# Fused cross-interaction kernel: a pair operand copied to PSUM by ScalarE, the sum over d in the ring of six banks, four rounded pair tiles, column tiles in the tail

## The chip, the cores and the metric

The kernel runs on one core of one Trainium2 chip. The metric is device time in microseconds (us), as the median of several executions. Engine names are those of the profile: PE is the matrix engine (PEld its weight loads), DVE the vector engine, ACT the scalar engine, POOL the GpSimd engine, SP the engine that issues most DMAs.

## The reference

A compressed interaction network with three layers over F = 39 fields, D = 16 and B = 1024 examples. All is fp32.

```python
x0 = xk = x                                    # [1024, 39, 16]
for idx, s in enumerate([128, 128, 128]):
    w = weights[idx].reshape(39, fields[idx], s)   # fields = [39, 128, 128]
    out = jnp.einsum('bid,bjd,ijs->bsd', x0, xk, w) + biases[idx][None, :, None]
    outs.append(out)
    xk = out
res = jnp.concatenate(outs[1:], axis=1)
return jnp.sum(res, axis=-1)                   # [1024, 256]
```

Only the second and third layers' outputs are returned, summed over d.

## The kernel before, in words

The 1024 x 16 (example, d) columns make N = 16384 columns. They are cut into 32 **chunks** of 512 columns, and each chunk into 4 **batches** of 128 columns.

**Layer 0** needs every unordered pair of fields. The pairs stand on partitions: six tiles of 128 pairs (`z`, t = 0 to 5) and a rest tile `zb` of 12 pairs (t = 6). A `z` tile is the product of two loaded operands, `xs` (one for each tile) and `xa` (one "form" for every two tiles), made on DVE at L564. The rest is made by DVE at L552 from two operands in `xb`. PE sums the tiles against `w0s` into the PSUM bank `o0_p`, one plain fp32 matmul of 512 columns for each tile (L690). Two tiles, t = 2 and 5 (`FINE`), are instead split into a rounded high part (`zfh`, ACT, L430) and the remainder (`zfl`, DVE, L581), and multiplied by three fp32r matmuls (L682 to L684). The rest goes the same way in one fp32r matmul with stacked rows (L675): ACT rounds it (`high_rest`, L423), POOL subtracts (`low_rest`, L345). ACT then rounds the finished sum of the chunk to `o0h` (L416), and DVE makes the remainder `o0l` (L571).

**Layer 1** computes, for each batch, ten **groups** of four fields (the last of three). A group is three matmuls (L718, L719, L720) into one bank of a **ring of six PSUM banks** `p`. Then each field's 128x128 piece is scaled by that field's x and added: groups 1, 3, 6 and 8 of a batch are read by ACT (L450, added by POOL), the other six by DVE (L599, a multiply-add for each field; field 0 is scaled by ACT, L438, to `t0`). PE may fill a bank again only when the engine that reads it is through, which is the wait in `consumed`. POOL adds the parts to `o1t`, ACT and POOL split it to `o1h` and `o1l`.

**The sum over d** (`g_sum`, L732 to L734) is three matmuls of 320 columns for batch b-2, issued after group 1 of batch b, into a bank of its own, `g_p`. ACT copies it to `gs` (`copy_g`, L475).

**Layer 2** runs over `gs` in three blocks of 40 batches, spread over slots of the chunks that follow them (`layer2`, L747, output in the ring's last bank while it is lent), and in a **tail** of 39 matmuls for the last 8 batches, 64 rows each (L774), which DVE adds to the bias (L662) before the last store.

A chunk has 40 **slots** (0 to 39), one for each group. All orders are written by hand as tables from slot to work: `DVE_PAIRS` says before which group DVE makes which `z` tile of the next chunk, `PE_PAIRS` when PE multiplies it, `ACT_FINE` and `DVE_FINE` when the rounded parts are made, `DVE_O0` = 35 when DVE makes `o0l`. Each engine runs its list in this order, and semaphores alone hold them together. `ring()` computes the bank of each group and its last user (`USER`).

Of the kernel before, what the change touches and what calls it, by code (L numbers as in the profile page):

```python
# [56 lines left out]
DVE_PAIRS = {slot: (n - 1) % NZ for n, slot in enumerate((0, 5, 7, 10, 15, 17, 20))}  # L57
PE_PAIRS = {slot + 8: t for slot, t in DVE_PAIRS.items() if t < NT}
PE_PAIRS.update({19: 2, 29: 5, 30: NT})
del PE_PAIRS[18], PE_PAIRS[28]  # L60
# [6 lines left out]
DVE_FIRST.update({24 + n: ((3, (n - 1) % NZ),) for n in range(NZ)})  # L67
PE_FIRST.update({27 + t: ((3, t),) for t in range(NZ)})
ACT_REST = (27, 2)
FINE = (2, 5)  # L70
ACT_FINE = {12: 2, 22: 5}
DVE_FINE = {14: 2, 24: 5}
# [4 lines left out]
ACT_WEIGHTS = {0: (3,), 1: (4, 5), 2: (6,), 3: (7,), 4: (8, 9)}  # L77
DVE_WEIGHTS = {2: 6, 5: 8}
# [59 lines left out]

def ring():

    bank, user, last, turn = [], [], {}, 0
    for g in range(NB * NQ):
        b = g // NQ
        if turn == RING - 1 and any(end <= b < end + 3 for end in ENDS):
            turn = 0
        bank.append(turn)
        user.append(last.get(turn))
        last[turn] = g
        turn = (turn + 1) % RING
    return bank, user  # L150
# [3 lines left out]
LENT = [max(g for g in range(end * NQ) if BANK[g] == RING - 1) for end in ENDS]  # L154


def cin_kernel(nc: bass.Bass, xp, xq, xr, xt, w0, b0, w1, b1, w2, b2, out, tail):
# [4 lines left out]
    with ctx:  # L162
# [47 lines left out]
        g_p = ctx.enter_context(nc.psum_tensor("g_p", [128, HB], f32))  # L210
# [123 lines left out]
        def _(pool):  # L334
# [62 lines left out]
        def _(act):  # L397
# [27 lines left out]
            def high_pairs(st, t):  # L425

                act.wait_ge(z_ready, made(st, t))
                if fined(st, t) > 1:
                    act.wait_ge(z_used, used(*last_fine(st, t)))
                act.activation(zfh[:, :], z[:, (st * NT + t) % ZR, :], ACT.Copy).then_inc(zfh_ready, 1)  # L430

            def scale_first(b):
# [5 lines left out]
                act.activation(t0[:, :], p_p[BANK[g]][:, 0:S], ACT.Copy, scale=xn[:, b // BPC % 2, b % BPC, 0:1])\  # L438
                   .then_inc(t0_ready, 1)

            def scale_group(b, q):
# [7 lines left out]
                for j, i in enumerate(fields_of(q)):  # L449
                    mul = act.activation(tm[:, k, S * j:S * j + S], p_p[BANK[g]][:, S * j:S * j + S], ACT.Copy,  # L450
# [18 lines left out]
            def copy_g(b):  # L469
# [5 lines left out]
                act.activation(gs[:, :, at:at + GB], g_p[:, 0:GB * FX].rearrange("p (b f) -> p f b", b=GB),  # L475
# [53 lines left out]
            copy_g(NB - 1)  # L529

        @block.vector
        def _(dve):
            def make_pairs(st, t):
# [5 lines left out]
                if c == 0 and t == (0 if st else 2):  # L539
                    dve.wait_ge(first_in[st], 64)  # L540
                if t == NT:
                    p = RK if c else REST
                    if c:
                        dve.wait_ge(xb_in, 16 * c)
                    if c == 1:
                        dve.wait_ge(z_used, used(LEAD, NT))
                    elif c:
                        dve.wait_ge(zr_ready, c - 1)
                    to, of = zb[0:p, a:e], [xb[0:p, k, a:e] for k in range(2)]
                    if c == 0:  # L550
                        to, of = to.rearrange("p (k s) -> p k s", s=S), [xb0[:, k, a // S:e // S, :] for k in range(2)]
                    dve.tensor_tensor(to, of[0], of[1], ALU.mult).then_inc(z_ready, 1)  # L552
# [11 lines left out]
                dve.tensor_tensor(z[:, v % ZR, 0:e - a], xs[:, t, a:e], xa[:, t // 2, a:e], ALU.mult)\  # L564
# [10 lines left out]
            def low_pairs(st, t):  # L575
# [3 lines left out]
                if n > 1:  # L579
                    dve.wait_ge(z_used, used(*last_fine(st, t)))  # L580
                dve.tensor_tensor(zfl[:, :], z[:, (st * NT + t) % ZR, :], zfh[:, :].bitcast(f32), ALU.subtract)\  # L581
                   .then_inc(zfl_ready, 1)

            def mac_group(b, q):
# [3 lines left out]
                for j, i in enumerate(fields_of(q)):  # L588
# [3 lines left out]
                    src, dst = p_p[BANK[g]][:, S * j:S * j + S], acc[:, b % 2, n % 2, :]  # L592
# [30 lines left out]
            for c in range(NCH):  # L623
                dve.wait_ge(xn_in[c % 2], (c // 2 + 1) * 16)
                for slot in range(SLOTS):
# [21 lines left out]
                    if q not in act_groups(b):  # L647
# [15 lines left out]
                                     op0=ALU.mult, op1=ALU.add).then_inc(tail_ready, 1)  # L663

        @block.tensor
        def _(pe):
            def layer0(st, t):
# [9 lines left out]
                if fine(st, t):  # L677
                    k = FINE.index(t)
# [10 lines left out]
                at, rows = (w0s[:, t, :], z[:, v % ZR, 0:e - a]) if t < NT else (w0s[0:REST, t, :], zb[0:REST, a:e])  # L689
                pe.matmul(o0_p[:, a:e], at, rows, start=(t == 0), stop=(t == NT)).then_inc(z_used, 1)  # L690

            def consumed(g):

                if g % NQ in act_groups(g // NQ):
                    pe.wait_ge(t_ready, taken(g))
                else:
                    pe.wait_ge(mac_done, macs(g))

            def group(b, q):
# [16 lines left out]
                dst = p_p[BANK[g]][:, 0:S * len(fields_of(q))]  # L716
# [5 lines left out]
            def g_sum(b):  # L722
# [48 lines left out]
            consumed(LENT[-1])  # L771
# [56 lines left out]
```

## Time and profile before

| | us |
|---|---|
| median of 3 runs | 1206.15 (1205.03 to 1207.42) |
| the profiled execution | 1203.93 |
| its span in the trace | 1202.1 |
| PE busy | 1177.0 (98%) |
| DVE busy | 1053.0 (88%) |
| POOL busy | 944.5 (79%) |
| ACT busy | 783.4 (65%) |

Busy time is the union of an engine's instructions. They overlap by some 0.07 us where they follow each other, so the spacing of the starts, and not the mean duration, says what one costs in a row of them. The mean granted TensorE clock over the span was 0.997.

### The profile page before, as it was taken

Reading aid. Unit: us, or ns where it says so; the run is one execution under the profiler, and the core shown is the slowest. Engines: PE = TensorE matmul, PEld = TensorE weight load, DVE = VectorE, ACT = ScalarE, POOL = GpSimd, SP = SyncE. Lnnn points to the kernel's source line nnn. Section 1 sums busy time; section 2 is a strip of 40 time slices with the busy share of each in tenths; the row PEclk is TensorE's granted clock in tenths of the full one; section 3 lists DMA queues with packets and bytes.
Section 4 is the critical chain, followed back from the end, with each engine's and each line's share of the span. In section 5 each row is a group of like instructions: output and inputs, shape, how many; then the busy total and the mean of one; then the engine's idle time right before and its main releaser. Section 6 shows DMA issues by size and latency. Waiting matters only on the chain.

```text
span 1202.1 us, 20288 instructions
## 1 busy us (share of the span) xinstructions
PE 1177.0 (98%) x5041; PEld 922.7 (77%) x5041; DVE 1053.0 (88%) x3169; ACT 783.4 (65%) x2601; POOL 944.5 (79%) x967
## 2 busy tenths in 40 slices
PE   5999999999999999999999999999999999999997
PEld 4677878777777778777777777787777777777787
DVE  5899999999998399999999998399999999999284
ACT  4477777767676277777676776277676677777173
POOL 5588888888887288888888888288888898888274
PEclk9999999999999999999999999999999999999999
DMA  7532252333322222222233221222222332221000
GB/s 209 174 107 70 79 174 73 90 92 98 98 87 54 62 72 87 83 78 88 91 97 97 93 72 49 87 64 79 89 79 90 95 98 95 70 73 60 12 6 3
DMA packets 97825, 101.50 MB, mean 84 GB/s; under 512 B 42980, under 2 KB 56900, under 8 KB 97580
## 3 DMA queue, kind: packets, MB, share of 16 engines
q1 hardware_dynamic: 96556, 99.15, 27.3%
q10 hardware_dynamic: 1152, 1.06, 0.3%
q8 instruction: 40, 0.66, 0.2%
q14 instruction: 77, 0.63, 0.2%
HBM read 93.88 MB, written 1.05 MB: 79 GB/s over the span
## 4 chain that ended last, share of the span: by engine, by line
PE 93%; DVE 5%; issue 1%; DMA 1%; ACT 1%; SPq 0%; DVEq 0%; ACTq 0%
PE p L718 23%; PE p L720 23%; PE p L719 23%; PE o_p L690 9%; PE p L747 5%; DVE acc L599 3%; PE g_p L732 1%; PE g_p L733 1%; PE g_p L734 1%; DVE z L564 1%; PE o_p L682 1%; PE o_p L684 1%; PE o_p L683 1%; PE p L774 1%; DMA gs<-w 1%
## 5 line engine op out<-in xcount | busy, mean ns | idle before, releaser
L599 DVE SCALAR_TENSOR_TENSOR acc<-p,xn,acc 128x128 f32<-128x128 f32 x2564 | 701.7, 338 | 91.8 <-PE p L720 89.2
L450 ACT ACTIVATE tm<-p,xn 128x128 f32<-128x128 f32 x2044 | 581.9, 368 | 206.8 <-PE p L720 205.8
L718 PE MATMUL p<-w1h,o0h 128*128 128x512 f32 (+1 forms) x1280 | 558.5, 436 | 6.9 <-DVE o0l L571 2.0
L720 PE MATMUL p<-w1h,o0l 128*128 128x512 f32 (+1 forms) x1280 | 499.3, 390 | 0.0
L719 PE MATMUL p<-w1l,o0h 128*128 128x512 f32 (+1 forms) x1280 | 498.8, 390 | 0.0
L381 POOL TENSOR_TENSOR su<-su,tm 128x512 f32<-128x512 f32 x255 | 352.6, 1383 | 86.7 <-issue 32.7
L718 PEld LDWEIGHTS p<-w1h,o0h 128*128 128x128 f32 x1280 | 241.6, 189 | 86.8 <-DVE acc L599 36.0
L719 PEld LDWEIGHTS p<-w1l,o0h 128*128 128x128 f32 x1280 | 241.8, 189 | 69.4 <-issue 29.9
L720 PEld LDWEIGHTS p<-w1h,o0l 128*128 128x128 f32 x1280 | 241.3, 189 | 51.5
L369 POOL TENSOR_TENSOR su<-tm 128x512 f32<-128x512 f32 x128 | 173.8, 1358 | 86.7 <-ACT tm L450 81.8
L564 DVE TENSOR_TENSOR z<-xs,xa 128x512 f32<-128x512 f32 (+2 forms) x204 | 209.1, 1029 | 0.6 <-DMA gs<-xr 0.4
L690 PE MATMUL o_p<-z,w0s 128*128 128x512 f32 (+2 forms) x288 | 139.3, 571 | 10.0 <-DVE z L564 9.9
L386 POOL TENSOR_TENSOR hs<-su 128x256 f32<-128x256 f32 x128 | 123.6, 966 | 10.0
L392 POOL TENSOR_TENSOR hs<-hs,acc 128x256 f32<-128x256 f32 x127 | 94.7, 746 | 15.0 <-DVE acc L599 5.4
L430 ACT ACTIVATE zfh<-z 128x512 fp32r<-128x512 f32 x60 | 37.9, 632 | 98.9 <-DVE z L564 98.9
L438 ACT ACTIVATE t<-p,xn 128x128 f32<-128x128 f32 x128 | 47.0, 368 | 77.6 <-PE p L720 74.8
L355 POOL TENSOR_TENSOR o1l<-o1t,o1h 128x128 fp32r<-128x128 f32 x127 | 74.6, 587 | 16.8
L690 PEld LDWEIGHTS o_p<-z,w0s 128*128 128x128 f32 x288 | 54.7, 198 | 24.3 <-DVE w0s L605 8.3
L747 PE MATMUL p<-gs,w2s 128*128 128x320 f32 x234 | 67.2, 434 | 2.3 <-ACT gs L475 2.3
L599 DVE SCALAR_TENSOR_TENSOR acc<-p,xn,b1row 128x128 f32<-128x128 f32 x128 | 43.7, 342 | 27.8 <-ACT t L438 26.9
L394 POOL TENSOR_TENSOR o1t<-hs 128x128 f32<-128x128 f32 x127 | 58.4, 460 | 10.0
L747 PEld LDWEIGHTS p<-gs,w2s 128*128 128x128 f32 x234 | 44.2, 190 | 19.9 <-ACT gs L475 3.6
(53 smaller groups left out, 727.9 us busy)
## 6 DMA issues: line engine op xcount, KB each, us to landing
xs<-xp SPq DMA_DIRECT2D x187, 256.0 KB, 3.5
xa<-xq SPq DMA_DIRECT2D x93, 256.0 KB, 2.7
xb<-xr SPq DMA_DIRECT2D x31, 304.0 KB
xd<-xe SPq DMA_DIRECT2D x256, 20.0 KB, 2.0
w2s<-w SPq DMA_DIRECT2D x1, 2496.0 KB, 9.3
xn<-xt SPq DMA_DIRECT2D x31, 78.0 KB, 1.8
gs<-w SPq DMA_DIRECT2D x9, 256.0 KB, 7.1
xs<-xp SPq DMA_DIRECT2D x1, 768.0 KB
```

The source lines that it names most:

```text
L369: pool.tensor_tensor(su[:, :], tm[:, 0, :], tm[:, 1, :], ALU.add).then_inc(pool_done, 1)
L381: pool.tensor_tensor(su[:, :], su[:, :], tm[:, k, :], ALU.add).then_inc(pool_done, 1)
L386: pool.tensor_tensor(hs[:, :, :].rearrange("p a s -> p (a s)"), su[:, 0:2 * S], su[:, 2 * S:4 * S], ALU.add).then_inc(pool_done, 1)
L392: pool.tensor_tensor(hs[:, :, :], hs[:, :, :], acc[:, b % 2, :, :], ALU.add).then_inc(pool_done, 1)
L450: mul = act.activation(tm[:, k, S * j:S * j + S], p_p[BANK[g]][:, S * j:S * j + S], ACT.Copy, scale=xn[:, b // BPC % 2, b % BPC, i:i + 1])
L564: dve.tensor_tensor(z[:, v % ZR, 0:e - a], xs[:, t, a:e], xa[:, t // 2, a:e], ALU.mult)\
L599: dve.scalar_tensor_tensor(out=dst, in0=src, scalar=xn[:, b // BPC % 2, b % BPC, i:i + 1], in1=dst if n >= 2 else t0[:, :] if n else b1row ...
L690: pe.matmul(o0_p[:, a:e], at, rows, start=(t == 0), stop=(t == NT)).then_inc(z_used, 1)
L718: pe.matmul(dst, high, wh, start=True, stop=False)
L719: pe.matmul(dst, high, wl, start=False, stop=False)
L720: pe.matmul(dst, low, wh, start=False, stop=True).then_inc(p_ready, 1)
L747: mm = pe.matmul(y2_p[:, 0:n], w2s[:, i, :], gs[:, i, 0:n], start=(i == 0), stop=(i == F - 1))
```

## The change

- **Operand in PSUM.** The bank `g_p` becomes `xa_p`. ACT copies each form of `xa` into it (`copy_form`, three for a chunk, at the slots of `ACT_FORMS`), and for the chunks from the third on DVE makes `z` from `xa_p` (PSUM) and `xs` (SBUF) instead of two SBUF tiles.
- **The sum over d in the ring.** `g_sum` takes its bank from the six of `p`. A batch now takes eleven turns of the ring instead of ten.
- **The rest as squares.** The pairs are dealt out anew, so that the rest tile holds products of a field with itself. One operand of it is loaded, and ACT squares it twice (76 and 12 partitions). DVE makes no `zb` any more except in the first chunk.
- **Four rounded tiles.** `FINE` is (1, 2, 4, 5), with two buffers of `zfh` and `zfl`.
- **New slots.** DVE makes t = 0 and 1 of the chunk after the next at slots 35 and 37 (`DVE_AHEAD`), and t = 2 to 5 of the next chunk at 4, 7, 14 and 17.
- **Tail.** The tail's matmuls alternate between output partitions 0 to 63 (even fields) and 64 to 127 (odd fields); ACT copies the odd half out and DVE adds it.
- **Start.** Three weight parts change engines or places in the order.

```diff
+DVE_AHEAD = {35: 0, 37: 1}
+DVE_PAIRS = {4: 2, 7: 3, 14: 4, 17: 5}
-FINE = (2, 5)
+FINE = (1, 2, 4, 5)
...
+def turns():
+
+    for b in range(NB):
+        for q in range(NQ):
+            yield "p", b * NQ + q, b
+            if q == PE_G and b >= 2:
+                yield "g", b - 2, b
+    yield "g", NB - 2, NB - 1
+    yield "g", NB - 1, NB - 1
...
-        g_p = ctx.enter_context(nc.psum_tensor("g_p", [128, HB], f32))
+        xa_p = ctx.enter_context(nc.psum_tensor("xa_p", [128, CH], f32))
...
-            for q in range(1, NW, 2):
+            for q in (1, 3, 5, 7, 8):
                 low_weights(pool, q)
...
-                act.wait_ge(z_ready, made(st, NT))
+                act.wait_ge(xb_in, 16 * c)
                 act.wait_ge(z_used, used(st - 1, NT))
-                act.activation(zr[:, :], zb[:, :], ACT.Copy).then_inc(zh_ready, 1)
+                act.activation(zr[:, :], xb[:, :], ACT.Square).then_inc(zh_ready, 1)
+                act.wait_ge(zh_ready, 2 * c - 1)
+                act.activation(xb[RL:RK, :], xb[RL:RK, :], ACT.Square).then_inc(zh_ready, 1)
+
+            def copy_form(st, k):
+
+                c = st - LEAD
+                act.wait_ge(xa_in[k], 16 * c)
+                if c > 2 or k:
+                    act.wait_ge(z_ready, made(st, 2 * k - 1) if k else made(st - 1, NT - 1))
+                act.activation(xa_p[:, :], xa[:, k, :], ACT.Copy).then_inc(xa_ready, 1)
...
-                dve.tensor_tensor(z[:, v % ZR, 0:e - a], xs[:, t, a:e], xa[:, t // 2, a:e], ALU.mult)\
+                of = xa[:, t // 2, a:e] if c < 2 else xa_p[:, :]
+                dve.tensor_tensor(z[:, v % ZR, 0:e - a], of, xs[:, t, a:e], ALU.mult)\
                    .then_inc(z_ready, 1)
...
+                    if slot in DVE_AHEAD and c + 2 < NCH:
+                        make_pairs(LEAD + c + 2, DVE_AHEAD[slot])
...
+            def place(what, n, b):
+
+                if USER[what, n] is not None:
+                    consumed(*USER[what, n])
...
-                dst = g_p[:, 0:GB * FX]
+                dst = place("g", b, min(b + 2, NB - 1))[:, 0:GB * FX]
...
             for i in range(F):
-                mm = pe.matmul(y2_p[0:TAIL, 0:S], gs[:, i, 0:TAIL], w2s[:, i, :], start=(i == 0), stop=(i == F - 1))
+                at = i % 2 * TAIL
+                mm = pe.matmul(y2_p[at:at + TAIL, 0:S], gs[:, i, 0:TAIL], w2s[:, i, :], start=(i < 2), stop=(i >= F - 2))
```

Where DVE's work stands at the end of a chunk and the start of the next, in the kernel before. `acc` is the multiply-add, and `acc<-p,xn,b1row` the first of a batch; the nine before `o0l` end slot 34.

```order
L599 SCALAR_TENSOR_TENSOR acc<-p,xn,b1row 128x128
L599 SCALAR_TENSOR_TENSOR acc<-p,xn,t 128x128
L599 SCALAR_TENSOR_TENSOR acc<-p,xn,acc 128x128 x9
L571 SCALAR_TENSOR_TENSOR o0l<-o_p,bias,o0h 128x512
L599 SCALAR_TENSOR_TENSOR acc<-p,xn,acc 128x128 x11
L552 TENSOR_TENSOR zb<-xb 76x512
```

The same place on DVE in the changed kernel:

```order
L628 SCALAR_TENSOR_TENSOR acc<-p,xn,acc 128x128 x9
L593 TENSOR_TENSOR z<-xa_p,xs 128x512
L600 SCALAR_TENSOR_TENSOR o0l<-o_p,bias,o0h 128x512
L628 SCALAR_TENSOR_TENSOR acc<-p,xn,acc 128x128 x4
L593 TENSOR_TENSOR z<-xa_p,xs 128x512
L628 SCALAR_TENSOR_TENSOR acc<-p,xn,acc 128x128 x7
L628 SCALAR_TENSOR_TENSOR acc<-p,xn,b1row 128x128
L628 SCALAR_TENSOR_TENSOR acc<-p,xn,t 128x128
L628 SCALAR_TENSOR_TENSOR acc<-p,xn,acc 128x128
L610 TENSOR_TENSOR zfl<-z,zfh 128x512
```

Two `z` tiles now stand ahead of the multiply-adds of slots 35 and 37, where one `o0l` stood alone; the rest tile after slot 39 is gone, and a `zfl` stands ahead of slot 2.

ACT at the start of a chunk, before (`t` is field 0 scaled, `tm` a group's fields, `zr` the rest, `gs` the copy of the sum over d):

```order
L450 ACTIVATE tm<-p,xn 128x128 x8
L438 ACTIVATE t<-p,xn 128x128
L450 ACTIVATE tm<-p,xn 128x128 x4
L423 ACTIVATE zr<-zb 76x512
L475 ACTIVATE gs<-g_p 128x40x8
```

And in the changed kernel:

```order
L477 ACTIVATE tm<-p,xn 128x128 x8
L457 ACTIVATE zfh<-z 128x512
L465 ACTIVATE t<-p,xn 128x128
L449 ACTIVATE xa_p<-xa 128x512
L477 ACTIVATE tm<-p,xn 128x128 x4
L439 ACTIVATE zr<-xb 76x512
L441 ACTIVATE xb<-xb 12x512
L502 ACTIVATE gs<-p 128x40x8
```

Three instructions of 512 columns are new before the fourth slot of a chunk: a rounding, a form's copy and the second square.

## Rows read from the trace of the kernel before

**Rows 1.** The page: busy times, and the chain that ended last.
```profile
PE 1177.0 (98%) x5041; PEld 922.7 (77%) x5041; DVE 1053.0 (88%) x3169; ACT 783.4 (65%) x2601; POOL 944.5 (79%) x967
PE 93%; DVE 5%; issue 1%; DMA 1%; ACT 1%; SPq 0%; DVEq 0%; ACTq 0%
```

**Rows 2.** Busy time in two stretches: an ordinary chunk, one with layer 2.
```profile
core 0: us, PE busy (x) PEld busy (x) DVE busy (x) ACT busy (x) POOL busy (x), PEclk, DMA share, GB/s
598.21:632.28 34.07, 34.07 (x148) 26.93 (x148) 32.70 (x100) 24.32 (x82) 29.54 (x31) 1.00 0.28 87
734.51:791.72 57.21, 55.82 (x227) 41.77 (x227) 32.63 (x100) 24.68 (x84) 28.32 (x31) 1.00 0.18 55
```

**Rows 3.** Timeline of PE: start us, us, line, tiles, count.
```profile
606.16 0.45 PE L718 MATMUL p<-w1h,o0h 128*128 128x512 f32 x1
606.45 0.40 PE L719 MATMUL p<-w1l,o0h 128*128 128x512 f32 x1
...
608.04 1.02 PE L690 MATMUL o_p<-z,w0s 128*128 128x512 f32 x2
608.50 0.80 PE L718 MATMUL p<-w1h,o0h 128*128 128x512 f32 x1
609.13 0.40 PE L719 MATMUL p<-w1l,o0h 128*128 128x512 f32 x1
...
613.94 0.40 PE L682 MATMUL o_p<-zfh,w0fh 128*128 128x512 f32 x1
...
614.62 0.34 PE L718 MATMUL p<-w1h,o0h 128*128 128x384 f32 x1
```

**Rows 4.** Timeline of DVE, slot 34 to the next chunk's start.
```profile
595.09 1.13 DVE L599 SCALAR_TENSOR_TENSOR acc<-p,xn,acc 128x128 f32<-128x128 f32 x4 [0.27 <-PE p L720]
596.20 0.75 DVE L571 SCALAR_TENSOR_TENSOR o0l<-o_p,bias,o0h 128x512 fp32r<-128x512 f32 x1
596.87 2.92 DVE L599 SCALAR_TENSOR_TENSOR acc<-p,xn,acc 128x128 f32<-128x128 f32 x11
599.71 1.38 DVE L552 TENSOR_TENSOR zb<-xb 76x512 f32<-76x512 f32 x1
```

**Rows 5.** Timeline of PE: group 2 of the next chunk begins.
```profile
600.04 0.39 PE L718 MATMUL p<-w1h,o0h 128*128 128x512 f32 x1
600.28 0.39 PE L719 MATMUL p<-w1l,o0h 128*128 128x512 f32 x1
```

**Rows 6.** Timeline of DVE before a late bank.
```profile
377.31 1.11 DVE L599 SCALAR_TENSOR_TENSOR acc<-p,xn,acc 128x128 f32<-128x128 f32 x4
```

**Rows 7.** Timeline of PE at that bank; brackets: idle before, and what ended it.
```profile
377.65 0.34 PE L720 MATMUL p<-w1h,o0l 128*128 128x384 f32 x1
378.48 0.50 PE L718 MATMUL p<-w1h,o0h 128*128 128x512 f32 x1 [0.49 <-DVE acc L599]
378.82 0.40 PE L719 MATMUL p<-w1l,o0h 128*128 128x512 f32 x1
```

**Rows 8.** Groups of instructions by form: busy us, mean ns, idle before.
```profile
L564 DVE TENSOR_TENSOR z<-xs,xa 128x512 f32<-128x512 f32 x186 | 202.3, 1088 | 0.0
L581 DVE TENSOR_TENSOR zfl<-z,zfh 128x512 fp32r<-128x512 f32 x60 | 45.2, 753 | 0.0
L571 DVE SCALAR_TENSOR_TENSOR o0l<-o_p,bias,o0h 128x512 fp32r<-128x512 f32 x31 | 23.3, 751 | 0.3 <-ACT o0h L416 0.3
L430 ACT ACTIVATE zfh<-z 128x512 fp32r<-128x512 f32 x60 | 37.9, 632 | 98.9 <-DVE z L564 98.9
L438 ACT ACTIVATE t<-p,xn 128x128 f32<-128x128 f32 x128 | 47.0, 368 | 77.6 <-PE p L720 74.8
```

**Rows 9.** Timeline of ACT: its four scales of slot 38.
```profile
597.95 1.14 ACT L450 ACTIVATE tm<-p,xn 128x128 f32<-128x128 f32 x4 [0.26 <-PE p L720]
```

**Rows 10.** Busy time in two stretches of the tail.
```profile
1189.00:1192.20 3.20, 3.00 (x14) 3.00 (x15) 0.00 (x0) 0.15 (x1) 0.00 (x0) 0.50 0.07 15
1192.20:1199.51 7.31, 7.20 (x66) 6.96 (x64) 0.00 (x0) 0.00 (x0) 0.00 (x0) 1.00 0.00 0
```

**Rows 11.** Timeline of DVE at the end.
```profile
1199.51 0.28 DVE L662 SCALAR_TENSOR_TENSOR y2t<-b2row,p 64x128 f32<-64x128 f32 x1 [11.60 <-PE p L774]
```

More of the change, by code:

```diff
@@ L55 @@
 ND = len(dve_fields(0))
[L57 to L60, printed above, removed]
+DVE_AHEAD = {35: 0, 37: 1}
+DVE_PAIRS = {4: 2, 7: 3, 14: 4, 17: 5}
+PE_PAIRS = {4: 0, 9: 1, 15: 2, 19: 3, 25: 4, 29: 5, 30: NT}
+ACT_FORMS = {1: 1, 11: 2, 24: 0}
 PE_G = 1
@@ L66 @@
 PE_FIRST.update({12 + t: ((2, t),) for t in range(NZ)})
[L67 removed]
+DVE_FIRST.update({25 + t: ((3, t),) for t in range(NT)})
 PE_FIRST.update({27 + t: ((3, t),) for t in range(NZ)})
 ACT_REST = (27, 2)
[L70 to L72 removed]
+FINE = (1, 2, 4, 5)
+ACT_FINE = {0: 1, 7: 2, 17: 4, 20: 5}
+DVE_FINE = {2: 1, 10: 2, 20: 4, 24: 5}
 SPLIT_FIRST = {10: 1, 19: 2}
@@ L136, in taken @@
     return b * len(ACT_GROUPS) + len([a for a in act_groups(b) if a <= q])
+def turns():
[6 more added lines that the diff above has]
+    yield "g", NB - 1, NB - 1
 def ring():
-    bank, user, last, turn = [], [], {}, 0
-    for g in range(NB * NQ):
-        b = g // NQ
+    bank, user, last, turn = {}, {}, {}, 0
+    for what, n, b in turns():
         if turn == RING - 1 and any(end <= b < end + 3 for end in ENDS):
             turn = 0
-        bank.append(turn)
-        user.append(last.get(turn))
-        last[turn] = g
+        bank[what, n] = turn
+        user[what, n] = last.get(turn)
+        last[turn] = (what, n, b)
         turn = (turn + 1) % RING
@@ L153 @@
 BANK, USER = ring()
-LENT = [max(g for g in range(end * NQ) if BANK[g] == RING - 1) for end in ENDS]
+LENT = [[(what, n, b) for what, n, b in turns() if b < end and BANK[what, n] == RING - 1][-1] for end in ENDS]
 def cin_kernel(nc: bass.Bass, xp, xq, xr, xt, w0, b0, w1, b1, w2, b2, out, tail):
@@ L182, in cin_kernel @@
         xs = sb("xs", [128, NT, CH])
-        xb = sb("xb", [RK, 2, CH])
+        xb = sb("xb", [RK, CH])
         z = sb("z", [128, ZR, CH])
-        zb = sb("zb", [RK, CH])
-        zfh = sb("zfh", [128, CH], f32r)
-        zfl = sb("zfl", [128, CH], f32r)
+        zfh = sb("zfh", [128, 2, CH], f32r)
+        zfl = sb("zfl", [128, 2, CH], f32r)
         w0fh = sb("w0fh", [128, len(FINE), S], f32r)
@@ L219, in cin_kernel @@
         ahead_in = sem("ahead_in")
+        xa_ready = sem("xa_ready")
+        rest_in = [sem(f"rest_in{k}") for k in range(LEAD + 1)]
         first_in = [sem(f"first_in{k}") for k in range(LEAD + 1)]
@@ L508, in _ @@
                         high_pairs(LEAD + c + 1, ACT_FINE[slot])
+                    if slot in ACT_FORMS or c == 0 and slot == 34:
+                        k = ACT_FORMS.get(slot, 0) if c else 0
+                        form = LEAD + c + 1 + (k == 0)
+                        if (c or slot == 34) and LEAD + 1 < form < LEAD + NCH:
+                            copy_form(form, k)
                     if slot == ACT_REST[c > 0] and c + 1 < NCH:
@@ L529, in _ @@
             copy_g(NB - 1)
+            act.wait_ge(y2_summed, len(ENDS))
+            act.activation(y2e[:, :], y2_p[TAIL:2 * TAIL, 0:S], ACT.Copy).then_inc(odd_ready, 1)
         @block.vector
@@ L539, in make_pairs @@
                 if c == 0 and t == (0 if st else 2):
-                    dve.wait_ge(first_in[st], 64)
+                    dve.wait_ge(first_in[st], 32)
                 if t == NT:
[L542 to L552, printed above, removed]
+                    dve.wait_ge(rest_in[st], 16)
+                    at = slice(a // S, e // S)
+                    dve.tensor_tensor(zb0[:, at, :], xb0[:, at, :], xb0[:, at, :], ALU.mult).then_inc(z_ready, 1)
                     return
@@ L681, in layer0 @@
                         pe.wait_ge(w0f_ready, len(FINE))
-                    pe.matmul(o0_p[:, a:e], w0fh[:, k, :], zfh[:, a:e], start=False, stop=False)
-                    pe.matmul(o0_p[:, a:e], w0fl[:, k, :], zfh[:, a:e], start=False, stop=False)
-                    pe.matmul(o0_p[:, a:e], w0fh[:, k, :], zfl[:, a:e], start=False, stop=False).then_inc(z_used, 1)
+                    pe.matmul(o0_p[:, a:e], w0fh[:, k, :], zfh[:, n, a:e], start=False, stop=False)
+                    pe.matmul(o0_p[:, a:e], w0fl[:, k, :], zfh[:, n, a:e], start=False, stop=False)
+                    pe.matmul(o0_p[:, a:e], w0fh[:, k, :], zfl[:, n, a:e], start=False, stop=False).then_inc(z_used, 1)
                     return
@@ L688, in layer0, with consumed @@
                     pe.wait_ge(o0l_ready, st)
[L689 to L695, printed above, removed]
-                else:
-                    pe.wait_ge(mac_done, macs(g))
+                at, rows = (w0s[:, t, :], z[:, v % ZR, 0:e - a]) if t < NT else (w0s[0:REST, t, :], zb0[:, a // S:e // S, :])
+                to = o0_p[:, a:e] if t < NT else o0_p[:, a:e].rearrange("p (k s) -> p k s", s=S)
+                pe.matmul(to, at, rows, start=(t == 0), stop=(t == NT)).then_inc(z_used, 1)
+            def consumed(what, n, b):
+                if what == "g":
+                    pe.wait_ge(g_ready, n + 1)
+                elif n % NQ in act_groups(b):
+                    pe.wait_ge(t_ready, taken(n))
+                else:
+                    pe.wait_ge(mac_done, macs(n))
+            def place(what, n, b):
+                if USER[what, n] is not None:
+                    consumed(*USER[what, n])
+                    k = len([end for end in ENDS if end <= b])
+                    if BANK[what, n] == RING - 1 and k and USER[what, n][2] < ENDS[k - 1]:
+                        pe.wait_ge(y2_ready, k)
+                return p_p[BANK[what, n]]
             def group(b, q):
@@ L790 @@
         for k in range(REP):
-            first[F * k:F * k + F, t], second[F * k:F * k + F, t] = f, (f + REP * t + k) % F
+            first[F * k:F * k + F, t], second[F * k:F * k + F, t] = f, (f + REP * t + k + 1) % F
         g = t // 2 * EXTRA + np.arange(EXTRA)
-        first[R3:, t], second[R3:, t] = g, (g + REP * NT + t % 2) % F
+        apart = np.where(np.isin((g + SHIFTS) % F, np.arange(FORMS * EXTRA, F)), SHIFTS, 0)
+        first[R3:, t], second[R3:, t] = g, (g + (apart if t % 2 else REP * NT + 1)) % F
     g = np.arange(FORMS * EXTRA, F)
+    g = np.concatenate([g, (g - SHIFTS) % F])
     for at in (0, RH, RL):
-        first[at:at + REST, NT] = np.concatenate([g, g])
-        second[at:at + REST, NT] = np.concatenate([(g + REP * NT) % F, (g + REP * NT + 1) % F])
+        first[at:at + REST, NT] = second[at:at + REST, NT] = g
         held[at:at + REST, NT] = True
-    rest = np.zeros((RK, 2, N), np.float32)
-    for k, of in enumerate((first, second)):
-        rest[held[:RK, NT], k] = by_field[of[:RK, NT][held[:RK, NT]]]
+    rest = np.zeros((RK, N), np.float32)
+    rest[held[:RK, NT]] = by_field[first[:RK, NT][held[:RK, NT]]]
     arrays = {
```

75 lines of the change are left out of this document (38 added, 37 removed).

## The prediction

> **What bounds the kernel now.** The page first: PE is busy for 98% of the span and holds 93% of the chain that ended last; DVE follows with 88% [rows 1]. Then the stretches: an ordinary chunk lasts 34.07 us with PE busy for all of it and DVE for 32.70 us; a chunk with layer 2 lasts 57.21 us, of which PE idles 1.4 [rows 2]. So the kernel is a full PE queue, with DVE only 4% behind it: a microsecond taken from PE comes off the end only if the engines that empty the ring still keep up. The timeline shows where they barely do. At 606.16 one group's first matmul is followed after 0.29 us by the second, against 0.23 us everywhere else [rows 3], and in a chunk with layer 2 a group waits outright for DVE [rows 7]. These two give the price of a late bank.
>
> **How late a bank may be.** DVE's last multiply-add ends at 377.31 + 1.11 = 378.42 [rows 6], the group's second matmul starts at 378.82 [rows 7]: 0.40 us from the bank being read to the second matmul. I use this 0.40 below, since it holds the semaphore and the weight load too.
>
> **Rounded tiles (gain on PE).** A plain tile starts at 608.04 and slows the group behind it, whose second matmul starts at 609.13; less that group's own first step of 0.23 a plain tile costs 0.86 us. A rounded one takes 613.94 to 614.62, 0.68 us [rows 3]. Two more tiles are rounded in each of 30 chunks: 60 x 0.18 = 10.8 us less on PE.
>
> **DVE's load.** It loses the rest tile (1.38 us a chunk, [rows 4]), gains two `zfl` of 0.75, and its six `z` change price. `z` from two SBUF tiles takes 1.09 us in the mean; the nearest instruction that reads PSUM and SBUF over 512 columns, `o0l`, takes 0.75 [rows 8] and costs 0.67 in a row, start to start (596.20 to 596.87, [rows 4]). I take 0.67 for the new `z`. Bounds: 1.02 (as before, less the overlap of 0.07) and, from below, 0.26, a multiply-add of 128 columns (2.92 us for eleven, [rows 4]). By the middle value DVE's chunk goes from 32.7 to about 32.7 - 1.3 + 1.4 - 6 x 0.35 = 30.7 us, against 33.7 that PE then needs. On average DVE gets air.
>
> That the price falls at all rests on POOL. The Trainium skill, page "SBUF — State Buffer", section "Who interferes with whom", says that a DVE instruction with two SBUF inputs contends with a GpSimd one that reads SBUF, and one with at most one such input does not. The 1.09 against 0.75 is what it would make of these rows, but `zfl`, with two SBUF inputs, takes 0.75 too [rows 8], which it would not; so the dear `z` stays a rival.
>
> **The ring (loss on PE).** This is the term that decides. The sum over d now takes a turn between groups 1 and 2, so the bank of slot 37 is wanted by group 2 of the next chunk, five groups on, where group 3 wanted it before. And the two `z` made ahead stand exactly before it (the order of DVE). In numbers of one chunk: DVE is idle before slot 34 (0.27 us, [rows 4]), so nothing of what follows can start earlier. Slots 35, 37 and 39 are the eleven multiply-adds from 596.87; the eighth ends at 596.87 + 8 x 0.26 + 0.07 = 599.02. Two `z` ahead of it make that 599.02 + 1.34 = 600.36. Group 2's second matmul then starts at 600.36 + 0.40 = 600.76, where it now starts at 600.28 [rows 5]: PE loses 0.48 us. Such a place comes in 30 chunks: +14.4 us. Slot 35, which gets one `z` ahead, has 0.9 us today (its bank is wanted six groups on) and keeps 0.2.
>
> **What that wait buys back.** After it DVE is 0.48 us less behind, and its backlog in slots 0 to 10 shrinks besides (before: rest tile and three `z` at about 1.1; now one `zfl` and two `z` of 0.67). So today's late banks go: 0.06 us in some 27 chunks, 1.6 us; and in each of three chunks with layer 2, 378.48 - 377.65 - 0.18 = 0.65 of waiting and 0.34 - 0.23 = 0.11 behind it [rows 7], 2.3 us together.
>
> **ACT.** Three forms, two more roundings and one more square, each of 512 columns, at 0.63 us (`zfh`, [rows 8]) are 3.8 us a chunk more on 24.3 of 34 us [rows 2]. The idle time covers them on average; the crowd is at the chunk's start. Slot 38's scales end at 599.09 [rows 9], `z` of t = 1 is there at 599.3, then the rounding to 599.9, `t0` (0.37, [rows 8]) to 600.2, the form to 600.8, group 1's scales to 601.9, two squares to 603.0 and the copy of the sum over d to 603.4. DVE wants `t0` at 601.1 (after slot 39), PE group 1's bank at 604.2, the sum's bank at 604.9. All are met by 0.9 us or more: cost 0. If that cover were gone by one rounding more, it would be lost at `t0`, some 0.3 us a chunk.
>
> **Other edits, no cost.** SP's loads: the next stage's operands are released at slots 37, 7 and 17 and wanted 10 slots or more later, with the DMA engines 28% busy [rows 2]. POOL keeps its list. Start: between -1 and +1 us; I take 0, as one part of the weights moves from a late DVE to POOL and four small splits are added beside it.
>
> **Tail.** 78 matmul instructions (two for each fp32 matmul): 14 in the 3.0 us in which the granted clock is 0.50 (1.2 GHz), after PE had idled for want of the last batch, and 64 in 7.2 us at full clock [rows 10], so 0.21 and 0.11 each. Running even and odd fields side by side halves both at best: 28 in the slow 3.0 us, 50 at 0.055 are 2.8, so 5.8 instead of 10.2. No row shows two tiles side by side; bounds 0 and 4.4, I take 4.1 because the instructions alternate in blocks of two. Behind it, ACT's copy (0.37, as `t0` [rows 8]) runs beside DVE's 0.28 [rows 11], then the addition, 0.28: +0.4. Net -3.7.
>
> Against the 4.1 speaks a rule of the Trainium skill, page "TensorE: Matmul & The Clock Gate", section "Part 3: Packing small matmuls": weight loads overlap matmuls in flight only where the row group differs, and here both tiles use all rows. The same section tells of a speedup of 2.38 for three column tiles. By the first the tail would gain nothing; that is the third rival.
>
> **Sum.** -10.8 + 14.4 - 1.6 - 2.3 - 3.7 = -4.0 us. Against the profiled execution, 1203.93, that is 1199.9; that execution lay 2.2 below the median of the runs, so I forecast 1206.15 - 4.0 = **1202.2 us**.
>
> **Rivals.**
> 1. *The bank of slot 37 is not late* (0.08). `z` would have to cost under 0.43 us. For it: nothing but that no row shows the form. Then -10.8 - 1.6 - 2.3 - 3.7 = -18.4, 1187.8 us.
> 2. *Slower: `z` stays as dear as it is* (0.14). If POOL or the longer multiply of two tensors and not the second SBUF port makes `z` cost 1.02, slot 37's bank is read at 601.06, and PE loses 0.48 + 0.70 = 1.18 us in each of 30 chunks, 21 more: 1223 us. It decides from 0.78 us a `z` on (2 x 0.11 x 30 = 6.4, which turns -4.0 into +2.4). Against it: the 0.75 of `o0l` in 31 of 31.
> 3. *Column tiles run one after the other* (0.18). All else as forecast, the tail +0.4: 1206.3 us, no change.
> 4. *Others* (0.10): an additional wait or one fewer of 0.2 us a chunk, 6 us either way.
>
> **Numbers.** The forecast's own case has 0.50, and by itself 1199.5 to 1205. This kernel's runs spread over 2.4 us, so 0.2% (2.4 us) is about what can be told from no change. Faster by more: 0.40 of the forecast's case, 0.08 and 0.05 of the others, 0.53. Within: 0.10 + 0.13 + 0.03 = 0.26. Slower: 0.14 + 0.05 + 0.02 = 0.21. The range leaves out rival 1 and most of rival 2: 1195 to 1211.
>
> **What would show it.** In the changed profile: an ordinary chunk of 34.1 us (34.07 - 0.36 - 0.06 + 0.48) with one wait of PE for DVE at its third group and no other; `z` with a mean of 0.75; a `zfh` that no longer waits long; PE's whole wait for DVE near 14 us; DVE's busy time down by some 60 us and ACT's up by some 110; the tail's matmuls in about 6 us. Wrong if that wait is missing or stands elsewhere, if `z` is over 0.85, or if the tail still takes 10 us.

## The result and the profile after

The changed kernel takes 1192.88 us (median of 4 runs, 1192.51 to 1194.11) against 1205.59 (1204.93 to 1207.42) of the kernel before: ratio 0.9894, 95% interval 0.9877 to 0.9911, 12.7 us less. The prediction said 1202.2 us, range 1195 to 1211. The direction was right; the gain was three times the forecast, and outside its range.

| | before | after |
|---|---|---|
| ordinary chunk | 34.07 | 33.97 |
| chunk with layer 2 | 57.21 to 57.25 | 55.28, 55.36, 55.80 |
| last group's end to the end of the span | 17.4 | 13.6 to 13.9 |
| ACT busy | 783.4 | 870.4 |
| DVE busy | 1053.0 | 1022.2 |

(us; the tail in two traces of the changed kernel.) The page after, where [rows 1] stood before, and the same two kinds of stretch as [rows 2]:

```profile
PE 1169.7 (98%) x5101; PEld 930.9 (78%) x5101; DVE 1022.2 (86%) x3201; ACT 870.4 (73%) x2785; POOL 905.3 (76%) x967
PE 95%; DVE 3%; DMA 1%; ACT 1%; issue 1%; SPq 0%; POOL 0%; DVEq 0%; ACTq 0%; POOLq 0%
```

```profile
core 0: us, PE busy (x) PEld busy (x) DVE busy (x) ACT busy (x) POOL busy (x), PEclk, DMA share, GB/s
596.32:630.29 33.97, 33.97 (x151) 27.34 (x150) 31.62 (x101) 27.17 (x89) 28.09 (x31) 1.00 0.28 82
732.23:787.59 55.36, 55.28 (x229) 42.04 (x228) 31.18 (x101) 27.70 (x90) 27.61 (x31) 1.00 0.19 54
1182.90:1186.10 3.20, 3.08 (x30) 3.08 (x32) 0.00 (x0) 0.07 (x1) 0.00 (x0) 0.51 0.05 10
1186.10:1189.34 3.24, 3.13 (x52) 2.89 (x48) 0.00 (x0) 0.07 (x1) 0.00 (x0) 0.96 0.00 0
```

The ordinary chunk lost only 0.10 us, each of the three chunks with layer 2 lost 1.4 to 2.0 of its 57.2. PE's idle time there was 57.21 - 55.82 = 1.39 us [rows 2] and is now 0.08. The last two stretches are the tail: 78 matmul instructions in 6.2 us instead of 10.2, 30 of them at the granted clock of 0.51 where there were 14 [rows 10].

**The late bank came, at the forecast place.** DVE and then PE at the start of the same kind of chunk, as in [rows 4] and [rows 5]:

```profile
593.19 1.13 DVE L628 SCALAR_TENSOR_TENSOR acc<-p,xn,acc 128x128 f32<-128x128 f32 x4 [0.27 <-PE p L761]
594.23 0.68 DVE L593 TENSOR_TENSOR z<-xa_p,xs 128x512 f32<-128x512 f32 x1
594.83 0.74 DVE L600 SCALAR_TENSOR_TENSOR o0l<-o_p,bias,o0h 128x512 fp32r<-128x512 f32 x1
595.49 1.12 DVE L628 SCALAR_TENSOR_TENSOR acc<-p,xn,acc 128x128 f32<-128x128 f32 x4
596.52 0.68 DVE L593 TENSOR_TENSOR z<-xa_p,xs 128x512 f32<-128x512 f32 x1
597.12 1.90 DVE L628 SCALAR_TENSOR_TENSOR acc<-p,xn,acc 128x128 f32<-128x128 f32 x7
...
599.70 1.13 DVE L610 TENSOR_TENSOR zfl<-z,zfh 128x512 fp32r<-128x512 f32 x1
```

```profile
598.00 0.31 PE L773 MATMUL p<-xd,o1l 128*128 128x320 f32 x1
598.29 0.50 PE L759 MATMUL p<-w1h,o0h 128*128 128x512 f32 x1
598.63 0.39 PE L760 MATMUL p<-w1l,o0h 128*128 128x512 f32 x1
```

The matmul at 598.29 should stand 0.15 us after the one at 598.00, and its successor 0.23 us behind it instead of 0.34: 0.25 us lost at the third group of an ordinary chunk. The forecast had 0.48. DVE needs 0.60 us for a `z` between its neighbours (594.23 to 594.83, 596.52 to 597.12), not 0.67.

**`z` from PSUM is free of POOL, and `zfl` now is not.** Extremes of the durations in ns, of the 180 `z` with a PSUM operand and of the 120 `zfl`:

```profile
L593 DVE TENSOR_TENSOR z<-xa_p,xs x180: 672/678/692, 63.2 to 1115.2; 128x512 f32<-128x512 f32 x180
L610 DVE TENSOR_TENSOR zfl<-z,zfh x120: 681/930/1786, 68.7 to 1136.8; 128x512 fp32r<-128x512 f32 x120
```

The prediction read the 0.75 us of `zfl` [rows 8] as a sign that two SBUF inputs do not contend with POOL. It was a matter of when `zfl` started. In the trace of the kernel before, it began 0.21 us before a short POOL instruction ended, and the next POOL instruction began 0.59 us after it:

```profile
714.08 0.46 POOL L394 TENSOR_TENSOR o1t<-hs 128x128 f32<-128x128 f32 x1
714.33 0.75 DVE L581 TENSOR_TENSOR zfl<-z,zfh 128x512 fp32r<-128x512 f32 x1
...
714.92 1.32 POOL L369 TENSOR_TENSOR su<-tm 128x512 f32<-128x512 f32 x1 [0.38 <-ACT tm L450]
```

In the changed kernel one starts behind a long POOL addition (the second of two; it began at 581.05 and took 1.29), and ends 0.55 us after that is over:

```profile
579.62 2.73 POOL L397 TENSOR_TENSOR su<-su,tm 128x512 f32<-128x512 f32 x2
...
581.17 1.72 DVE L610 TENSOR_TENSOR zfl<-z,zfh 128x512 fp32r<-128x512 f32 x1
```

The two traces give a rule for the duration. Of the 186 `z` of 512 columns in the kernel before, the 38 that began with POOL idle took 0.67 to 0.68 us; the other 148 took what the running POOL instruction had left, plus 0.54 to 0.55 us. Of its 60 `zfl`, 57 met a POOL instruction with 0.18 to 0.22 us left and took 0.73 to 0.77. In the changed kernel 112 of the 120 `zfl` took what POOL had left plus 0.55; seven found POOL idle (0.68) and one did not fit. So a `z` with both operands in SBUF is as cheap as the new one when POOL is idle, and its 1.09 us was waiting for POOL.

The Trainium skill, page "SBUF — State Buffer", section "Who interferes with whom", says that a DVE instruction with two SBUF inputs contends with a GpSimd instruction that reads SBUF, and that one with at most one SBUF input does not. Both traces agree: 0.67 to 0.69 us for the `z` from PSUM whatever POOL did, and the durations above for `z` and `zfl` with two SBUF inputs.

### The profile page after: what moved, and what is told of

Its sections match the earlier page's. It is cut to its first block, busy times and chain, and to the rows that moved or that the text cites. A ratio compares the mean times of both kernels' runs of the same rounds, so it can differ in the third digit from the quotient of the medians.

```text
span 1192.3 us, 20828 instructions
## 1 busy us (share of the span) xinstructions
PE 1169.7 (98%) x5101; PEld 930.9 (78%) x5101; DVE 1022.2 (86%) x3201; ACT 870.4 (73%) x2785; POOL 905.3 (76%) x967
## 4 chain that ended last, share of the span: by engine, by line
PE 95%; DVE 3%; DMA 1%; ACT 1%; issue 1%; SPq 0%; POOL 0%; DVEq 0%; ACTq 0%; POOLq 0%
PE p L759 24%; PE p L760 24%; PE p L761 24%; PE p L786 5%; PE o_p L725 5%; PE o_p L716 2%; PE o_p L717 2%; PE o_p L718 2%; PE p L771 2%; PE p L772 2%; PE p L773 2%; DVE acc L628 1%; DMA gs<-w 1%; DVE z L593 1%; PE o_p L709 1%
## 5 line engine op out<-in xcount | busy, mean ns | idle before, releaser
L759 PE MATMUL p<-w1h,o0h 128*128 128x512 f32 (+1 forms) x1280 | 535.8, 419 | 3.4 <-ACT o0h L432 1.8
L397 POOL TENSOR_TENSOR su<-su,tm 128x512 f32<-128x512 f32 x255 | 337.6, 1324 | 95.7 <-POOL o1l L371 27.3
L610 DVE TENSOR_TENSOR zfl<-z,zfh 128x512 fp32r<-128x512 f32 x120 | 132.2, 1102 | 0.0
L593 DVE TENSOR_TENSOR z<-xa_p,xs 128x512 f32<-128x512 f32 x180 | 122.3, 679 | 0.3 <-issue 0.3
L402 POOL TENSOR_TENSOR hs<-su 128x256 f32<-128x256 f32 x128 | 103.8, 811 | 10.0
L725 PE MATMUL o_p<-z,w0s 128*128 128x512 f32 (+2 forms) x168 | 77.4, 550 | 12.0 <-DVE z L593 12.0
L457 ACT ACTIVATE zfh<-z 128x512 fp32r<-128x512 f32 x120 | 78.2, 651 | 3.3 <-DVE z L593 0.5
L410 POOL TENSOR_TENSOR o1t<-hs 128x128 f32<-128x128 f32 x127 | 67.9, 535 | 9.9
L371 POOL TENSOR_TENSOR o1l<-o1t,o1h 128x128 fp32r<-128x128 f32 x127 | 58.9, 463 | 16.8
L487 ACT ACTIVATE o1h<-o1t 128x128 fp32r<-128x128 f32 x127 | 41.2, 324 | 33.3 <-POOL o1t L410 33.3
```

The source lines that it names most:

```text
L397: pool.tensor_tensor(su[:, :], su[:, :], tm[:, k, :], ALU.add).then_inc(pool_done, 1)
L402: pool.tensor_tensor(hs[:, :, :].rearrange("p a s -> p (a s)"), su[:, 0:2 * S], su[:, 2 * S:4 * S], ALU.add).then_inc(pool_done, 1)
L593: dve.tensor_tensor(z[:, v % ZR, 0:e - a], of, xs[:, t, a:e], ALU.mult)\
L610: dve.tensor_tensor(zfl[:, n % 2, :], z[:, (st * NT + t) % ZR, :], zfh[:, n % 2, :].bitcast(f32), ALU.subtract)\
L725: pe.matmul(to, at, rows, start=(t == 0), stop=(t == NT)).then_inc(z_used, 1)
L759: pe.matmul(dst, high, wh, start=True, stop=False)
```

## The experiments

Times are medians of 4 to 10 runs, ratios are to the kernel before on the same chip (1204.8 to 1205.0 us).

**Where the late bank comes from.** The changed kernel with the two `z` ahead at earlier slots:

```diff
-DVE_AHEAD = {35: 0, 37: 1}
+DVE_AHEAD = {29: 0, 32: 1}
```

> The changed kernel with the two z tiles made ahead at slots 29 and 32 instead of 35 and 37 (chunk 0 keeps its slots). Theory A, the bank of slot 37 is the one late bank of an ordinary chunk: the third group's wait of 0.25 us goes, a chunk falls from 33.97 to 33.72 us, the kernel from 1192.9 to about 1185.4 us (ratio to before 0.983). Theory B, DVE as a whole is short and the wait only moves to another bank: chunk stays within 0.05 us of 33.97, time within 2 us of 1192.9.

Measured 1185.97 us, ratio 0.9845 (0.9828 to 0.9862), 6.9 us less than the changed kernel. PE is busy for all of the chunk, and the late bank at the third group is gone:

```profile
592.17:625.90 33.73, 33.73 (x150) 27.34 (x150) 32.30 (x101) 27.05 (x88) 28.17 (x31) 1.00 0.28 83
727.10:782.14 55.04, 55.02 (x229) 42.11 (x228) 31.88 (x101) 27.58 (x90) 27.66 (x31) 1.00 0.19 54
```

Theory A holds: 33.97 to 33.73 (the three chunks with layer 2 lose 0.26, 0.33 and 0.77 us). DVE was busier than in the changed kernel (32.30 against 31.62 us), and PE did not wait: it was a matter of order, not of load.

**What the PSUM operand is worth.** Copies and waits stay, only DVE's operand goes back:

```diff
-                of = xa[:, t // 2, a:e] if c < 2 else xa_p[:, :]
+                of = xa[:, t // 2, a:e]
```

> The changed kernel, but DVE reads xa from SBUF although ACT still makes the PSUM copy and DVE still waits for it. Theory A, the PSUM operand frees z from POOL: z goes back from 0.68 to 1.0 us or more, the late bank at the third group costs 0.3 to 0.8 us more in each of 30 chunks, and others come: 1205 to 1218 us. Theory B, the copy is of no use and DVE's air hides z's price: 1191 to 1195 us.

Measured 1215.23 us, ratio 1.0086 (1.0071 to 1.0101): 22.4 us slower than the changed kernel, above the range's middle, and slower than the kernel before. An ordinary chunk takes 34.69 us, PE idles again:

```profile
606.64:641.33 34.69, 34.42 (x151) 27.23 (x150) 32.48 (x100) 27.05 (x89) 29.53 (x31) 1.00 0.26 81
```

The two `z` ahead, and the POOL instruction that the first of them meets:

```profile
604.04 1.29 POOL L385 TENSOR_TENSOR su<-tm 128x512 f32<-128x512 f32 x1 [0.89 <-ACT tm L477]
...
604.50 1.37 DVE L593 TENSOR_TENSOR z<-xa,xs 128x512 f32<-128x512 f32 x1
...
607.49 0.68 DVE L593 TENSOR_TENSOR z<-xa,xs 128x512 f32<-128x512 f32 x1
```

So the rest of the change stands on this one operand. The prediction's rival with a dear `z` had priced it at 21 us. That the price fits is partly luck: the rival had both `z` at 1.02, while here one takes 1.37 beside POOL and the other 0.68, and PE's delay is spread over the first three groups. The expectation of 1.0 us or more for `z` missed too; the mean was 0.89.

**What the column tiles are worth.** The changed kernel with the old tail:

```diff
-                at = i % 2 * TAIL
-                mm = pe.matmul(y2_p[at:at + TAIL, 0:S], gs[:, i, 0:TAIL], w2s[:, i, :], start=(i < 2), stop=(i >= F - 2))
+                mm = pe.matmul(y2_p[0:TAIL, 0:S], gs[:, i, 0:TAIL], w2s[:, i, :], start=(i == 0), stop=(i == F - 1))
```

> The changed kernel with the tail of the kernel before (all 39 matmuls to output partitions 0 to 63, no copy by ACT, no addition). Theory A, the column tiles run side by side and give 3.4 us: 1196.3 us, tail matmuls 10.2 us instead of 6.2. Theory B, the tail's gain comes from another clock state at its start: the time stays within 1 us of 1192.9.

Measured 1197.11 us, ratio 0.9937 (0.9922 to 0.9951): 4.2 us more than the changed kernel. From the last group to the end of the span 17.5 us, as before (17.4), against 13.6 to 13.9. Theory A, whose gain was some 0.8 us low.

**What a rounded tile is worth.** The changed kernel with two of the four:

```diff
-FINE = (1, 2, 4, 5)
+FINE = (2, 5)
```

(`ACT_FINE` and `DVE_FINE` keep the entries of t = 2 and 5.)

> The changed kernel with two rounded tiles (t = 2 and 5) instead of four. Theory A, a rounded tile saves PE 0.16 us and nothing else of it reaches the end: 60 x 0.16 = 9.6 us more, 1202.5 us, chunk 34.29. Theory B, the roundings' load on DVE and ACT gives a part back, above all at the third group where one zfl stands: the chunk rises by 0.2 at most, 1199 us or less.

Measured 1202.28 us, ratio 0.9981 (0.9971 to 0.999), 9.4 us more, the chunk 34.29 for 33.97:

```profile
600.16:634.45 34.29, 34.29 (x149) 26.98 (x148) 29.41 (x99) 26.25 (x86) 27.07 (x31) 1.00 0.27 82
```

Theory A. Two more `zfl` and `zfh` cost DVE 2.2 us and ACT 0.9 us a chunk (31.62 - 29.41, 27.17 - 26.25), and none of it reached the end.

**What the ring's extra turn costs.** The kernel before, with only the sum over d moved into the ring (`turns`, `ring`, `place` of the change; `g_p` unused):

```diff
-                dst = g_p[:, 0:GB * FX]
+                dst = place("g", b, min(b + 2, NB - 1))[:, 0:GB * FX]
```

> The kernel before with the sum over d put in the ring of six, nothing else (the bank it had stands unused). Theory A, the bank arithmetic of the prediction holds: group 12 now wants the bank of slot 7, which is free 0.22 us before group 13 starts, 1.16 us later than group 12; with the 0.16 a bank must be free ahead, PE waits 1.1 us in every ordinary chunk: about +30 us and a little more in the three with layer 2, 1235 to 1240 us. Theory B, a turn more in the ring costs nothing by itself: 1205 us.

Measured 1234.01 us, ratio 1.0244 (1.0229 to 1.0259), 29.2 us more; an ordinary chunk takes 35.18 us in the median, 1.11 more. DVE and PE at that bank:

```profile
622.14 1.89 DVE L609 SCALAR_TENSOR_TENSOR acc<-p,xn,acc 128x128 f32<-128x128 f32 x7
```

```profile
623.31 0.50 PE L734 MATMUL p<-w1h,o0h 128*128 128x512 f32 x1 [0.83 <-DVE acc L609]
```

The arithmetic of banks holds to 0.01 us a chunk. The three chunks with layer 2 stayed at 57.22, though: there the ring is one bank shorter already, and their waits only changed place. That part of the expectation missed, and with it the time fell just below the 1235 to 1240 us expected.

**Why layer 2's chunks gained so much.** The kernel before has a wait that the prediction did not read. ACT stands at slot 12 until DVE has made `z`, and the copy which layer 2's first matmul needs stands behind it:

```profile
382.75 0.63 ACT L430 ACTIVATE zfh<-z 128x512 fp32r<-128x512 f32 x1 [1.36 <-DVE z L564]
383.28 0.32 ACT L467 ACTIVATE xe<-xn 128x156 fp32r<-128x156 f32 x1
383.51 0.42 ACT L475 ACTIVATE gs<-g_p 128x320 f32<-128x320 f32 x1
```

```profile
383.98 0.81 PE L747 MATMUL p<-gs,w2s 128*128 128x320 f32 x2 [0.77 <-ACT gs L475]
```

To test it, the kernel before with the rounding behind the copy:

```diff
-ACT_FINE = {12: 2, 22: 5}
-DVE_FINE = {14: 2, 24: 5}
+ACT_FINE = {14: 2, 22: 5}
+DVE_FINE = {17: 2, 24: 5}
```

> The kernel before, with ACT's rounding of t = 2 at slot 14 instead of 12 (and DVE's remainder of it at 17 instead of 14). In the kernel before, ACT stands at slot 12 waiting for z, and the copy of the sum over d that layer 2 needs stands behind it at slot 13. Theory A, that is the cause of PE's wait of 0.8 us at the first matmul of each layer-2 block: it goes, three times 0.8 us, 1202.7 us, ordinary chunks stay at 34.07. Theory B, the copy is late for another reason (the sum itself): the wait stays, within 1 us of 1205.

Measured 1336.51 us, ratio 1.1088 (1.107 to 1.1107). Neither theory's time: DVE's remainder at slot 17 came 3.4 us too late for PE at slot 19, in each ordinary chunk. The question itself is still answered, in the chunks where layer 2's work fills those slots: 56.14 instead of 57.21. A second try, with DVE at slot 15 and PE at 21:

```diff
-PE_PAIRS.update({19: 2, 29: 5, 30: NT})
+PE_PAIRS.update({21: 2, 29: 5, 30: NT})
```

> The kernel before, again with ACT's rounding of t = 2 behind the copy of the sum over d (slot 14), but now DVE's remainder at slot 15 and PE's three matmuls of it at slot 21 instead of 19, so that PE meets a finished tile. Theory A (ACT's wait for z stood ahead of the copy): the idle time before layer 2's first matmuls goes, about 0.8 us in each of three chunks (57.22 to about 56.4), ordinary chunks at 34.05 to 34.10: 1202.4 us against 1204.8. Theory B (the sum itself is late): the three chunks stay at 57.22. With either, if PE still waits for the tile at slot 21, the ordinary chunks rise and the three chunks alone decide.

Measured 1211.87 us, ratio 1.0054 (1.004 to 1.0067):

```profile
603.66:638.10 34.44, 34.38 (x149) 26.75 (x148) 33.07 (x100) 24.39 (x83) 29.47 (x31) 1.00 0.29 86
741.40:797.60 56.20, 55.60 (x227) 41.76 (x226) 32.56 (x100) 24.68 (x84) 28.29 (x31) 1.00 0.19 56
```

Layer 2's matmuls no longer idle before their first in either kernel, and these chunks fall by 1.0 us: theory A for the wait. The ordinary chunks rise by 0.37, because `zfl` at slot 15 delays a bank that slot 21 wants; on balance the kernel is slower. The changed kernel has no such wait of ACT, since its `z` are made earlier: ACT waited 98.9 us for `z` before [rows 8] and 0.5 after:

```profile
L457 ACT ACTIVATE zfh<-z 128x512 fp32r<-128x512 f32 x120 | 78.2, 651 | 3.3 <-DVE z L593 0.5
```

**A fifth rounded tile.** The kernel with the earlier `z`, and t = 3 rounded too:

```diff
-FINE = (1, 2, 4, 5)
+FINE = (1, 2, 3, 4, 5)
```

(`ACT_FINE` gets 12: 3, `DVE_FINE` 15: 3.)

> The changed kernel with the z tiles ahead at slots 29 and 32 and a fifth rounded tile (t = 3; ACT at slot 12, DVE at 15). Theory A, PE is the bound and DVE has 1.8 us of air a chunk: 0.16 us less in 30 chunks, 4.8 us under 1186.0, 1181.2 us, chunk 33.57. Theory B, one more zfl of 1.1 us (POOL holds it) brings back a late bank in the middle of the chunk: 1184 us or more.

Measured 1182.95 us, ratio 0.9819 (0.9804 to 0.9834), the fastest of all, 22 us under the kernel before. The chunk fell as theory A has it:

```profile
591.76:625.33 33.57, 33.57 (x151) 27.52 (x151) 32.14 (x102) 27.55 (x89) 28.64 (x31) 1.00 0.28 83
```

The time is 1.8 us above the expectation, and the trace shows where: the three chunks with layer 2 take 55.41 to 55.44 us, where the kernel with the earlier `z` has 55.02 to 55.04 and the expectation took off another 0.16. The new rounding at ACT's slot 12 stands ahead of the copy of the sum over d, and layer 2 waits for that copy again:

```profile
379.66 0.66 ACT L457 ACTIVATE zfh<-z 128x512 fp32r<-128x512 f32 x1
...
380.40 0.46 ACT L502 ACTIVATE gs<-p 128x320 f32<-128x320 f32 x1
...
380.92 1.07 PE L787 MATMUL p<-gs,w2s 128*128 128x320 f32 x3 [0.54 <-ACT gs L502]
```

That is 1.7 us in the three chunks; one ordinary chunk of 33.89 adds 0.3 in this trace.

**Is the first chunk longer?** In the first trace of the changed kernel it took 50.57 us, before 49.22.

> The changed kernel once more, for a second trace. If the 50.57 us of its first chunk is chance (the weights' loads), the first chunk comes near 49.2 and the profiled span near 1191; if it belongs to the change, it stays at 50.5.

Measured 1192.79 us (ratio 0.9899, 0.9885 to 0.9913); the first chunk took 49.14 us, the span 1190.5. Over all traces it is 49.1 to 51.1 in variants of either kernel. It differs between executions of one kernel and is no part of the change; what sets it stays open.

## Why the prediction was wrong, step by step

| term | forecast | measured | from |
|---|---|---|---|
| two more rounded tiles, 30 chunks | -10.8 | -9.4 | the kernel with two rounded tiles |
| bank of slot 37 late, 30 chunks | +14.4 | +6.9 to +7.7 | earlier `z`: its time; its chunks in the trace |
| today's late banks in ordinary chunks | -1.6 | about -1.4 | 27 x 0.05 in the trace |
| waits in layer 2's chunks | -2.3 | -5.6 | see below |
| tail | -3.7 | -4.2 | the kernel with the old tail |
| sum | -4.0 | -13.7 to -12.9 | whole change: -12.7, repeated -12.3 |

The two steps that failed make nearly all of the miss:

- **The late bank was over-priced by 7 us.** Place, bank, number and calibration were right: DVE's last multiply-add of slot 37 to the second matmul is 0.39 us, as from [rows 6, 7]. Wrong was the price of one `z`, 0.60 us instead of 0.67. I took the whole step from `o0l` at 596.20 to 596.87 [rows 4], though `o0l` does another operation. Two `z` (0.597 each) make 0.15 of the 0.23 us. Another 0.07 is that `o0l` did not follow slot 34 at once before: ACT's `o0h`, its input, ended only just before it started (slot 34 to the next instruction is 1.11 us before [rows 4] and 1.04 now). The first `z` now fills that gap. The last 0.01 is `o0l` itself. A delay just above its threshold multiplies an error: 10% on `z` was 30% on the wait.
- **Layer 2's chunks were read at one wait of three.** The three fell together from 171.68 to 166.44 us. Of these 5.2 us, 3 x 0.32 are the rounding, and new late banks cost them 0.26 + 0.33 + 0.77, so the waits that went make 5.6 us. The forecast took the one at 378.48, 0.76 us a chunk [rows 7]. A second stands two groups later (0.37 us: 0.26 ahead of the group and 0.11 inside it), and the third is layer 2's wait for ACT, 0.8 us. [rows 2] had them all in one number, 1.4 us of idle PE, which the prediction quoted and did not reconcile with its 0.65.

Points that held: PE is the bound and no other engine took its place; ACT's 87 us of additional work (110 forecast) were covered (its `t0`, form and squares at a chunk's start delayed nobody); the tiles of the tail run side by side, 6.2 us for 78 instructions against 10.2. The Trainium skill, page "TensorE: Matmul & The Clock Gate", section "Part 3: Packing small matmuls", says that weight loads overlap matmuls in flight only where the row group differs; both tiles use all rows, and the measured pace decides against that rule here.

Two smaller sizes were off. DVE's busy time fell by 31 us and not by 60, since `zfl` costs 1.10 in the mean instead of 0.75. The rounded tile was taken at 0.18 and is 0.16: one pair of rows rounded to 0.01 us is too coarse for a term that counts 60 times.

None of the prediction's three signs of being wrong came (no wait, a `z` over 0.85, a tail of 10 us): they tested where things happen, and the sizes failed. Of the rivals, the dear `z` did not come; forced, it cost 22.4 us for 21. The first, in which no bank is late, gave 1187.8 and lies nearer to the result than the forecast by luck: the bank was late, and moving the `z` away gave 1186.0. The chances were spread around one sum whose terms were single readings; the range had no room for an error in two of them that went the same way.

What stays open: why the late bank costs 0.77 us in the last chunk with layer 2 and 0.26 and 0.33 in the other two. The rest as squares and the new start were not run by themselves.

## What to carry to other kernels

Where a ring of buffers passes work between engines, the cost of an instruction on the consumer is set by its place: two `z` of 0.6 us on DVE cost nothing that could be seen at slots 29 and 32, and 7 us over the kernel at 35 and 37, while a higher DVE load did not matter. Reconcile the waits that you name with the idle time of the bounding engine in the same stretch before forecasting; what is left over is a wait not yet read. Look at a price that sits just above a threshold from both sides, as a small error in it becomes a large one in the sum.

## What the runs showed of the hardware

- A DVE multiply of two tensors over 512 columns costs 0.68 us with one operand in PSUM in 180 of 180 cases, with POOL at work or not. With both in SBUF it costs 0.67 to 0.68 with POOL idle, and else what the running POOL instruction has left plus 0.55 us, with a mean of 1.09 [rows 8]. That the contention then showed at `zfl` (0.75 to 1.10) was not expected.
- Two column tiles of 64, alternating in blocks of two fp32 instructions, run at twice the pace of one, also at the lower clock: 30 instructions in 3.2 us at 0.51, 14 before at 0.50 [rows 10].
- After an idle time of PE of 3.37 us the granted clock fell in one chunk and not in the next, in the same kernel (the first try with the rounding moved). Of its 27 ordinary chunks with such a wait it fell in 23, which take 39.0 us or more, and not in four, which take 37.7 to 37.8. PE's first matmul after the wait and the stretch behind it, in the one, and a whole chunk of either kind:

```profile
651.07 0.80 PE L682 MATMUL o_p<-zfh,w0fh 128*128 128x512 f32 x1 [3.37 <-DVE zfl L581]
```

```profile
651.00:654.60 3.60, 3.53 (x10) 3.01 (x11) 1.94 (x9) 0.00 (x0) 1.88 (x2) 0.54 0.09 31
```

```profile
631.80:670.98 39.18, 35.81 (x148) 28.04 (x148) 33.67 (x100) 24.38 (x82) 29.41 (x31) 0.96 0.25 75
670.98:708.72 37.74, 34.37 (x149) 26.83 (x149) 33.59 (x100) 24.38 (x83) 29.43 (x31) 1.00 0.26 79
```

  At the lower level (1.2 GHz) that stretch cost 39.18 - 37.74 = 1.4 us beyond the wait. A wait of that length had two prices in one trace.
